# VectorE writes the lower rotary queries ahead of the lower latent queries; TensorE's FFN loop takes two tiles a pass

## The chip, the core and the metric

One Trainium2 chip, one of its NeuronCores. The metric is the device time of one execution in microseconds. The core's engines run streams of their own and meet only at semaphores: TensorE (PE, its weight loads PEld), VectorE (DVE), ScalarE (ACT), GpSimd (POOL) and SyncE (SP), which here issues DMAs.

## What is computed

A cross-attention layer with compressed queries and keys, then a gated FFN with ternary weights and 8-bit activations, on 4 x 512 rows of 512 numbers:

```python
x = x + _L0_xattn_ref(_layernorm(x), ctx_2048, itok_BxS_0_1023, W_kvc, W_dq, W_uq, W_qr, W_uk, W_kr, W_uv, W_o)
x = x + _L0_ffn_ref(_layernorm(x), gate_w, gate_b, val_w, val_b, out_w, out_b)
# attention: 16 heads of 128, rotary part of 64, scale 1/sqrt(192)
scores = (einsum(q_nope, k_nope) + einsum(q_rope, k_rope)) * scale
good = (k_ids <= seg) & (k_ids >= seg - 8)        # seg: the row's segment id
out = softmax(where(good, scores, -1e30)) @ v @ W_o
# FFN, hidden size 2048; bit_linear rounds x to 8 bits by row and w to -1, 0, 1 times a mean
bit_linear(silu(bit_linear(x, gate)) * bit_linear(x, val), out_w)
```

## The kernel before

The rows are sorted by segment id at the start and cut into T = 16 tiles of 128. A tile's rows see at most NARROW = 96 keys in these inputs, so the branch W == 1 of the program runs on every engine, with one key window a tile (NU = NG = 4 turns a tile, HU = 4 heads a turn). Each engine then runs phase1 (attention, tile by tile) and phase2 (FFN, tile by tile).

Queries are kept in two 16-bit parts, a high and a low one, in two buffers that alternate by turn. The latent part of four heads goes to q16 (tile ql, 128 x 512 elements a part) and the rotary part to qr16 (tile qrt, 128 x 256 a part).

**One turn of phase1, W == 1.** It is counted U = 4 i + u for tile i and turn u.

- TensorE (tile, lines 579 to 600): scores (L528 to L555, first matmul L540, last L553), then project for the next turn's four heads (rotary L514 to L516 into ps_qb, latent L523 to L525 into ps_qa), in turn 2 also the next tile's latent_q, then out_proj of the turn before last (L575), mix of the last turn (L564), and in turn 1 a transposition of the next tile's x. Scores of turn U wait for the exponentials of turn U - 1, then for ql_ready, then for qr_ready, and in a tile's first turn then for win_ready and keys_in.
- DVE (tile, lines 1478 to 1550): the row maximum of the scores (L1486) and its scaling (L1489), rope_mul for the next turn's queries (L1449, L1453: tA and tB from PSUM), in turn 1 norm (L1307), in turns 2 and 3 key work, the reciprocal of the sums (L1517), in turn 0 statistics of the next tile (to L1303), then latent_low (L1432) and rope_low (L1440) for the next turn, in turn 2 q_low (L1325, L1326), then latent_out (L1460).
- ACT: four exponentials (L878), the high latent part (L841, semaphore lat_hi), weight work (L901 or L860, L867), the high part of the probabilities (L853), and the copy of the mixed values (L847).
- POOL: rope_add for the next turn (L1056: tA = tA + tB; L1059: the high rotary part, semaphore rope_hi), then the probabilities' scaling (L1087), then their low part (L1091).

latent_low writes the low latent part from q16's high part, in SBUF, and ps_qa, in PSUM; it waits for lat_hi and gives ql_ready. rope_low writes the low rotary part from qr16's high part and tA, both in SBUF; it waits for rope_hi and gives qr_ready.

**phase2.** TensorE's ffn(t) (L677) runs gate_val for the first half of the hidden units (bias matmuls L648, then L653), down for tile t - 2's second half (L665), gate_val for the second half, turn_xq for the next tile (L635, L636), and down for tile t - 1's first half. ACT applies SiLU (L941) and rounds h (L947, L950), DVE multiplies (L1635) and takes maxima (L1627). SP turns the rounded h by DMA. gate_val waits for DVE's products (h_ready) of the chunks whose PSUM banks it writes. ACT's and DVE's loops already take two tiles a pass, since their buffers alternate; TensorE's loop takes one, for t = 2 to 14.

Of the kernel before, what the change touches and what calls it, by code (L numbers as in the profile page):

```python
# [49 lines left out]
T = TOK // P  # L50
# [12 lines left out]
def wait(eng, sem, value):  # L63

    if not (isinstance(value, int) and value <= 0):
        eng.wait_ge(sem, value)


def build(nc, x, ctxT, itok, itokT, cs, cosn, sinn, wkvc, wdq, uqT, ukT, uvT, wo, qr, kr, gate, val, outw,
# [3 lines left out]
    with ctx:  # L73
# [309 lines left out]
        def _(pe):  # L383
# [293 lines left out]
            def ffn(t, behind=2, last=False):  # L677
                if behind:
                    gate_val(t, 0)
                if behind == 2:  # L680
                    down(t - 2, 1)
                if behind:
                    gate_val(t, 1)
                if not last:
                    turn_xq(t + 1)
                if behind == 1:
                    pe.wait_ge(S["out_added"], T)
                if behind:
                    down(t - 1, 0)

            def phase2():

                ffn(0, behind=0)
                ffn(1, behind=1)
                with pe.Fori(2, T - 1) as t:
                    ffn(t)
                ffn(T - 1, last=True)
                down(T - 2, 1)
                turn_last()
                down(T - 1, 0, last=True)  # L700
                down(T - 1, 1, last=True)
# [486 lines left out]
        def _(dve):  # L1188
# [192 lines left out]
            def phase1(W):  # L1381
# [6 lines left out]
                def first_key(i):  # L1388
                    if W == 1:
                        return dve.value_load(off_i[0:1, bass.ds(i, 1)], min_val=0, max_val=TOK - NARROW)  # L1390
                    return (i // 4) * LK
# [36 lines left out]
                def latent_low(i, g):  # L1428

                    G = i * NG + g  # L1430
                    dve.wait_ge(S["lat_hi"], G + 1)
                    nc.vector.scalar_tensor_tensor(out=q16[g % 2][:, 1, :, :], in0=q16[g % 2][:, 0, :, :], scalar=lsc,  # L1432
                                                   in1=ps_qa[:, :].rearrange("p (h n) -> p h n", h=GH),
                                                   op0=ALU.mult, op1=ALU.subtract).then_inc(S["ql_ready"], 1)

                def rope_low(i, g):

                    G = i * NG + g
                    dve.wait_ge(S["rope_hi"], G + 1)
                    nc.vector.scalar_tensor_tensor(out=qr16[g % 2][:, 1, :, :], in0=qr16[g % 2][:, 0, :, :], scalar=LOW, in1=tA[:, :, :],  # L1440
                                                   op0=ALU.mult, op1=ALU.subtract).then_inc(S["qr_ready"], 1)
# [36 lines left out]
                def tile(i, first=False, last=False):  # L1478
                    for u in range(NU):
                        U, g = i * NU + u, u // W  # L1480
                        sc3 = ps_s[u % 2][:, 0:HU * KW].rearrange("p (j n) -> p j n", j=HU)
                        p3 = pr[u % 2][:, 0:HU * KW].rearrange("p (j n) -> p j n", j=HU)
                        ends = u == NU - 1 and not last
                        off = first_key(i + 1) if ends and W > 1 else None
                        dve.wait_ge(S["sc_done"], U + 1)
                        nc.vector.tensor_reduce(mx[u % 2][:, :], sc3, AX.X, ALU.max).then_inc(S["max_done"], 1)  # L1486
                        dve.wait_ge(S["max_done"], U + 1)
                        if W == 1:
                            nc.vector.tensor_scalar(nm[u % 2][:, :], mx[u % 2][:, :], nsexp, None, ALU.mult).then_inc(S["nm_done"], 1)  # L1489
                        else:  # L1490
                            nc.vector.tensor_tensor(p3, sc3, mx[u % 2][:, :].unsqueeze(2).to_broadcast([P, HU, KW]),
                                                    ALU.subtract).then_inc(S["sub_done"], 1)
                        if ends and W > 1:
                            windows(i + 1, off)
                        if u == 1 and not last and W > 1:
                            norm(i + 1, S["rstd_ready"], S["xn_ready"])
                        if u == 1 and last:
                            dve.wait_ge(S["xt_done"], T)
                            norm_x(0)
                            quant_x(0)  # L1500
                        if u == NU - 1 and last:
                            norm_x(1)
                        if W == 1 and g < NG - 1:
                            rope_mul(i, g + 1)
                        elif W == 1 and not last:
                            rope_mul(i + 1, 0)
                        if W == 1 and ends:
                            take_keys(i + 1)
                        if W == 1 and u == 1 and not last:
                            norm(i + 1, S["rstd_ready"], S["xn_ready"])  # L1510
                        if W == 1 and u == 2 and not last:
                            stage_low(i + 1)
                        dve.wait_ge(S["exp_done"], U + 1)
                        if W > 1:
                            nc.vector.tensor_reduce(sm[u % 2][:, :], p3, AX.X, ALU.add).then_inc(S["sum_done"], 1)
                            dve.wait_ge(S["sum_done"], U + 1)
                        nc.vector.reciprocal(rc[u % 2][:, :], sm[u % 2][:, :]).then_inc(S["rec_done"], 1)  # L1517
                        if u % W == 0 and W > 1:
                            if g < NG - 1:
                                rope_mul(i, g + 1)  # L1520
                            elif not last:
                                rope_mul(i + 1, 0)
                        if u == 0 and first:
                            dve.wait_ge(S["x_ld"], 16 * (T - 1))
                        if u == 0 and not last:
                            wait(dve, S["xt_done"], i + 1)
                            stats(i + 1, S["bn_done"], S["aggr_done"], S["veps_done"])
                        if last and u in (0, 2):
                            stats(u // 2, S["bn2"], S["aggr2"], S["veps2"])
                        if W == 1 and g < NG - 1:  # L1530
                            latent_low(i, g + 1)
                            rope_low(i, g + 1)
                            if g == 2 and not last:
                                q_low(i + 1)
                        elif W == 1 and not last:
                            latent_low(i + 1, 0)
                            rope_low(i + 1, 0)
                        p_low(U, u % 2)
                        if not (first and u == 0):
                            latent_out(U - 1, (u - 1) % 2)  # L1540
                        if u == 0 and W > 1:
                            keys_low(i)
                        if u == 1 and not first:
                            add_out(i - 1, S["op_done"], i * NU)
                        if u == W and not last:
                            x_low(i + 1)
                        if u % W == 0 and g == 2 and not last and W > 1:
                            q_low(i + 1)
                        if u % W == 0 and g == 2 and last:
                            scale_x(0)  # L1550
# [112 lines left out]
            def ffn(t, par, ended=2, turn=True, norms=True):  # L1663
                if turn:
                    quant_x(t + 1)
                if ended:
                    chunk(t, par, 0)
                    chunk(t, par, 1)
                max_h(t, par, 1)
                if ended == 2:  # L1670
                    finish(t - 2)
                if ended:
                    scale_o(t - 1)
                if norms:
                    stats(t + 2, S["bn2"], S["aggr2"], S["veps2"])
                chunk(t, par, 2)
                chunk(t, par, 3)
                max_h(t, par, 3)
                if not ended:
                    add_out(T - 1, S["op_last"], 1)  # L1680
                if turn:
                    scale_x(t + 1)
                quant_h(t)
                if norms:
                    norm_x(t + 2)
# [88 lines left out]
```

## Time and profile before

| | |
|---|---|
| median of 3 runs | 743.7 us (743.66 to 745.13) |
| profiled execution | 746.28 us, its span 744.5 us |
| TensorE matmuls | busy 683.5 us (92% of the span) |
| VectorE | 575.0 us (77%) |
| ScalarE | 508.1 us (68%) |
| GpSimd | 346.8 us (47%) |

The busy time of an engine is the sum of its instructions without their overlap; semaphore waits, registers and branches are not in it. The attention loop fills the span from about 94 us to 540 us, the FFN the rest. TensorE's granted clock is at its full level in both. An instruction's row gives its start, its duration, and behind it in brackets how long its engine had idled and who released it. Neighbouring instructions of one engine can overlap by 0.08 us on DVE and 0.16 us on TensorE in these records, since the next starts while the last drains.

### The profile page before, as it was taken

The page shows a single profiled execution, that of the slowest core. Times are in us where ns is not written, and L with a number is a line of the kernel's source. Part 1 is how long each engine was busy: PE and PEld are TensorE (multiplying, and loading weights), DVE is VectorE, ACT ScalarE, POOL GpSimd, SP SyncE. Part 2 cuts the span into 40 slices and gives each one's busy share as a digit, 9 for nine tenths or more (in the row PEclk, how much of TensorE's full clock was granted, in tenths as well). Part 3 has the DMA queues.
Part 4 walks back from the last instruction along what each step waited for, and adds up shares of the span by engine and source line. Part 5 has one row for each costly group of instructions (what it writes and reads, how often), then busy time and mean ns, then how long its engine had stood idle before and what let it go on. Part 6 is the DMA issues. An engine that isn't in the chain of part 4 may idle for free.

```text
span 744.5 us, 17565 instructions
## 1 busy us (share of the span) xinstructions
PE 683.5 (92%) x5800; PEld 420.1 (56%) x5818; DVE 575.0 (77%) x1347; ACT 508.1 (68%) x1177; POOL 346.8 (47%) x568
## 2 busy tenths in 40 slices
PE   5976869999999999899999999999899999999994
PEld 2444356676676676676766776776544444444442
DVE  4644877988888888878878978978768888888862
ACT  3688566666666666667877877877747767667671
POOL 2054155565565555554565565555323343442421
PEclk9955999999999999999999999999999999999998
DMA  9976025434334324324344344343213222232231
GB/s 320 335 264 225 1 37 119 86 94 121 90 85 127 104 65 130 110 56 116 54 130 113 61 123 113 62 122 114 44 29 72 57 70 64 63 85 56 70 64 54
DMA packets 121155, 76.40 MB, mean 103 GB/s; under 512 B 103456, under 2 KB 106656, under 8 KB 120992
## 3 DMA queue, kind: packets, MB, share of 16 engines
q1 hardware_dynamic: 117792, 65.50, 34.4%
q0 software_dynamic: 3328, 10.49, 4.4%
q8 instruction: 15, 0.25, 0.1%
q14 instruction: 20, 0.16, 0.1%
HBM read 47.08 MB, written 4.19 MB: 69 GB/s over the span
## 4 chain that ended last, share of the span: by engine, by line
PE 35%; issue 19%; POOL 17%; ACT 13%; DVE 11%; DMA 3%; POOLq 0%; ACTq 0%; DVEq 0%; SPq 0%
PE bank L653 14%; PE bank L665 6%; POOL tA L1056 4%; POOL pr_all L1087 4%; POOL qrt L1059 3%; PE bank L575 3%; ACT pr_all L878 3%; ACT win L847 2%; PE bank L391 2%; PE bank L484 2%; DVE mx L1486 2%; POOL cs_sb L1030 2%; DVE tB L1453 2%; DVE win L1460 2%; ACT psplit L739 1%
## 5 line engine op out<-in xcount | busy, mean ns | idle before, releaser
L575 PE MATMUL bank<-vo,win 128*128 128x512 f16 x768 | 176.2, 379 | 0.3 <-DVE win L1460 0.2
L878 ACT ACTIVATE pr_all<-bank,nm,factors 128x96 f32<-128x96 f32 x256 | 107.0, 428 | 93.0 <-DVE nm L1489 93.0
L575 PEld LDWEIGHTS bank<-vo,win 128*128 128x128 f16 x768 | 73.1, 98 | 76.6 <-DVE win L1460 0.5
L653 PE MATMUL bank<-tern,xnT 128*128 128x512 bf16 x496 | 112.6, 379 | 2.3 <-issue 2.2
L1056 POOL TENSOR_TENSOR tA<-tA,tB 128x256 f32<-128x256 f32 x64 | 49.9, 780 | 137.8 <-DVE tB L1453 137.8
L1460 DVE TENSOR_TENSOR win<-bank,win 128x512 f16<-128x512 f32 x64 | 44.3, 692 | 58.6 <-ACT win L847 58.6
L1091 POOL TENSOR_TENSOR psplit<-pr_all,psplit 128x384 f16<-128x384 f32 x64 | 58.6, 916 | 49.0 <-ACT psplit L853 49.0
L653 PEld LDWEIGHTS bank<-tern,xnT 128*128 128x128 bf16 x512 | 47.4, 98 | 60.2 <-issue 7.2
L523 PE MATMUL bank<-qcs,projw 128*128 128x128 f16 x768 | 75.7, 220 | 0.0
L1635 DVE SCALAR_TENSOR_TENSOR vo<-bank,small,vo 128x512 f32<-128x512 f32 x64 | 46.6, 749 | 26.5 <-ACT vo L941 15.4
L665 PE MATMUL bank<-tern,vo 128*128 128x512 bf16 x254 | 60.0, 379 | 1.4 <-ACT vo L976 1.0
L1087 POOL TENSOR_TENSOR pr_all<-pr_all,rc 128x384 f32<-128x384 f32 x64 | 52.9, 826 | 11.9 <-DVE rc L1517 11.9
L941 ACT ACTIVATE vo<-bank,small 128x512 f32<-128x512 f32 x64 | 42.1, 681 | 21.2 <-PE bank L653 21.1
L524 PE MATMUL bank<-qcs,projw 128*128 128x128 f16 x256 | 56.4, 220 | 0.0
L525 PE MATMUL bank<-qcs,projw 128*128 128x128 f16 x256 | 56.4, 220 | 0.0
L1453 DVE TENSOR_TENSOR tB<-bank,csT 64x256 f32<-64x256 f32 x128 | 54.0, 422 | 1.7
L564 PE MATMUL bank<-pt_sb,win 96*128 96x512 f16 x192 | 52.0, 379 | 2.6 <-DMA pt_sb<-psplit 2.6
L523 PEld LDWEIGHTS bank<-qcs,projw 128*128 128x128 f16 x768 | 54.3, 99 | 0.0
L853 ACT CAST psplit<-pr_all 128x384 f16<-128x384 f32 x64 | 32.6, 509 | 31.7 <-POOL pr_all L1087 30.8
L550 PE MATMUL bank<-win,ql 128*128 128x96 f16 x768 | 54.0, 207 | 0.0
L947 ACT ACTIVATE vo<-vo,magic,small 128x1024 f32<-128x1024 f32 x30 | 37.1, 1237 | 24.6 <-DVE small L1648 24.6
L553 PE MATMUL bank<-win,qrt 128*128 128x192 f16 x384 | 53.3, 249 | 0.0
(245 smaller groups left out, 1607.7 us busy)
## 6 DMA issues: line engine op xcount, KB each, us to landing
stage<-in_gate SPq DMA_DIRECT2D x16, 512.0 KB, 4.1
stage<-in_val SPq DMA_DIRECT2D x16, 512.0 KB, 4.8
stage<-in_outw SPq DMA_DIRECT2D x16, 512.0 KB, 5.7
tern<-in_wo SPq DMA_DIRECT2D x1, 4096.0 KB, 25.4
vo<-in_ctxT SPq DMA_DIRECT2D x3, 1024.0 KB, 11.4
stage<-in_uqT SPq DMA_DIRECT2D x1, 1536.0 KB, 15.9
x_all<-in_itok SPq DMA_DIRECT2D x1, 1024.0 KB, 5.4
vo<-in_ctxT SPq DMA_DIRECT2D x4, 256.0 KB, 6.8
```

Of the source, the lines that this page charges most:

```text
L523: nc.tensor.matmul(o, uqk1[:, w, h, :], qcs[:, 0, q, :], start=(w + q == 0), stop=False)
L524: nc.tensor.matmul(o, uqk2h[:, h, :], qcs[:, 1, 1, :], start=False, stop=False)
L525: mm = nc.tensor.matmul(o, uqk2l[:, h % 8, :], qcs[:, 1 + h // 8, 0, :], start=False, stop=True)
L575: mm = nc.tensor.matmul(ps_out[:, :], ol[u % 2][:, q, j, :], vo[:, h, w, :], start=(h + w + q == 0), stop=(h == H - 1 and w == 1))
L653: mm = nc.tensor.matmul(ps[half][:, :], xqT[:, k, :], w[:, k, c * 512:(c + 1) * 512], start=False, stop=(k == KD - 1))
L665: mm = nc.tensor.matmul(ps_o[:, :], hqT[:, k, :], tern_o[:, k, :], start=(k == 0), stop=(k == FK - 1))
L878: ins = nc.scalar.activation(pr[u % 2][:, j * KW:(j + 1) * KW], ps_s[u % 2][:, j * KW:(j + 1) * KW], ACT.Exp, scale=sexp, bias=nm[u % 2][: ...
L1056: nc.gpsimd.tensor_tensor(tA[:, :, :], tA[:, :, :], tB[:, :, :], ALU.add).then_inc(S["rope_sum"], 1)
L1087: nc.gpsimd.tensor_tensor(p3, p3, rc[u % 2][:, :].unsqueeze(2).to_broadcast([P, HU, KW]), ALU.mult).then_inc(S["p_ready"], 1)
L1091: nc.gpsimd.tensor_tensor(psplit[:, 1, :].rearrange("p (j k) -> p j k", j=HU)[:, :, 0:KW], p3, psplit[:, 0, :].rearrange("p (j k) -> p j k ...
L1453: ins = nc.vector.tensor_tensor(tB[here, :, :], ps_qb[there, 0:n * P].rearrange("p (j n) -> p j n", j=n), csT[there, 1, :].unsqueeze(1).to ...
L1460: nc.vector.tensor_tensor(ol[r][:, 1, :, :], ps_ol[:, 0:HU * P].rearrange("p (j n) -> p j n", j=HU), ol[r][:, 0, :, :], ALU.subtract).then ...
```

## The change

In DVE's tile, rope_low is called ahead of latent_low, for both the turns inside a tile and the last turn, which prepares the next tile's first queries. The first pair, ahead of tile 0, keeps its order. In TensorE's phase2 the loop over t = 2 to 14 becomes a loop over i = 1 to 6 with the tiles 2 i and 2 i + 1, and tile 14 follows it outside.

```diff
@@ -692,8 +692,10 @@
 
                 ffn(0, behind=0)
                 ffn(1, behind=1)
-                with pe.Fori(2, T - 1) as t:
-                    ffn(t)
+                with pe.Fori(1, T // 2 - 1) as i:
+                    ffn(2 * i)
+                    ffn(2 * i + 1)
+                ffn(T - 2)
                 ffn(T - 1, last=True)
                 down(T - 2, 1)
                 turn_last()
@@ -1528,13 +1530,13 @@
                         if last and u in (0, 2):
                             stats(u // 2, S["bn2"], S["aggr2"], S["veps2"])
                         if W == 1 and g < NG - 1:
+                            rope_low(i, g + 1)
                             latent_low(i, g + 1)
-                            rope_low(i, g + 1)
                             if g == 2 and not last:
                                 q_low(i + 1)
                         elif W == 1 and not last:
+                            rope_low(i + 1, 0)
                             latent_low(i + 1, 0)
-                            rope_low(i + 1, 0)
                         p_low(U, u % 2)
                         if not (first and u == 0):
                             latent_out(U - 1, (u - 1) % 2)
```

## Rows read from the trace of the kernel before

**Rows 1.** Stretches: from:to, length, busy us (instructions) of each engine, clock, DMA share, GB/s.
```profile
257.24:284.98 27.74, 27.04 (x290) 18.93 (x289) 23.23 (x53) 18.55 (x58) 16.20 (x25) 1.00 0.37 99
...
577.50:589.10 11.60, 11.41 (x61) 5.02 (x61) 9.66 (x24) 7.95 (x10) 4.33 (x9) 1.00 0.30 69
...
566.00:577.50 11.50, 11.34 (x61) 5.00 (x61) 9.66 (x24) 7.94 (x10) 4.36 (x9) 1.00 0.35 71
```

**Rows 2.** Order of time, turn 0 to turn 1: start, us, engine, line, operation.
```profile
264.58 0.83 POOL L1087 TENSOR_TENSOR pr_all<-pr_all,rc 128x384 f32<-128x384 f32 x1
...
264.86 0.74 DVE L1432 SCALAR_TENSOR_TENSOR ql<-ql,factors,bank 128x512 f16<-128x512 f16 x1
265.51 0.42 DVE L1440 SCALAR_TENSOR_TENSOR qrt<-qrt,tA 128x256 f16<-128x256 f16 x1
...
266.08 0.32 PE L540 MATMUL bank<-mask,identb 128*128 128x384 bf16 x1
...
266.94 0.69 DVE L1460 TENSOR_TENSOR win<-bank,win 128x512 f16<-128x512 f32 x1 [1.01 <-ACT win L847]
```

**Rows 3.** Order of time, turn 1 to turn 2.
```profile
270.51 0.68 POOL L1059 TENSOR_TENSOR qrt<-tA,factors 128x256 f16<-128x256 f32 x1
...
270.78 0.75 DVE L1432 SCALAR_TENSOR_TENSOR ql<-ql,factors,bank 128x512 f16<-128x512 f16 x1
271.15 0.82 POOL L1087 TENSOR_TENSOR pr_all<-pr_all,rc 128x384 f32<-128x384 f32 x1
271.44 0.82 DVE L1440 SCALAR_TENSOR_TENSOR qrt<-qrt,tA 128x256 f16<-128x256 f16 x1
...
272.59 0.33 PE L540 MATMUL bank<-mask,identb 128*128 128x384 bf16 x1
```

**Rows 4.** Order of time, turn 2 to turn 3.
```profile
279.02 0.71 DVE L1432 SCALAR_TENSOR_TENSOR ql<-ql,factors,bank 128x512 f16<-128x512 f16 x1
279.18 0.83 POOL L1087 TENSOR_TENSOR pr_all<-pr_all,rc 128x384 f32<-128x384 f32 x1 [0.51 <-DVE rc L1517]
...
279.66 0.63 DVE L1440 SCALAR_TENSOR_TENSOR qrt<-qrt,tA 128x256 f16<-128x256 f16 x1
...
280.43 0.32 PE L540 MATMUL bank<-mask,identb 128*128 128x384 bf16 x1
```

**Rows 5.** Order of time, turn 3 to the next tile's turn 0.
```profile
285.78 0.83 POOL L1087 TENSOR_TENSOR pr_all<-pr_all,rc 128x384 f32<-128x384 f32 x1
...
285.86 1.02 DVE L1440 SCALAR_TENSOR_TENSOR qrt<-qrt,tA 128x256 f16<-128x256 f16 x1
...
287.23 0.32 PE L540 MATMUL bank<-mask,identb 128*128 128x384 bf16 x1 [0.56 <-DVE qrt L1440]
```

**Rows 6.** Order of time, turn 1: DVE's norm beside POOL's sum.
```profile
269.66 1.06 DVE L1307 TENSOR_SCALAR xn<-x_all,mv,rstd 128x512 f32 x1
269.72 0.72 POOL L1056 TENSOR_TENSOR tA<-tA,tB 128x256 f32<-128x256 f32 x1 [0.54 <-DVE tB L1453]
```

**Rows 7.** Order of time: the maxima of turns 1 to 3, end of turn 3's scores.
```profile
267.55 0.55 DVE L1486 TENSOR_REDUCE mx<-bank 128x4 f32<-128x384 f32 x1
...
274.98 0.55 DVE L1486 TENSOR_REDUCE mx<-bank 128x4 f32<-128x384 f32 x1
...
281.35 0.41 PE L553 MATMUL bank<-win,qrt 128*128 128x192 f16 x3
...
281.98 0.55 DVE L1486 TENSOR_REDUCE mx<-bank 128x4 f32<-128x384 f32 x1
```

**Rows 8.** Order of time, FFN: mid-tile, and the end of a pass.
```profile
639.76 1.41 DVE L1635 SCALAR_TENSOR_TENSOR vo<-bank,small,vo 128x512 f32<-128x512 f32 x2 [1.07 <-ACT vo L941]
...
641.31 0.40 PE L648 MATMUL bank<-brow,sxT 32*128 32x512 bf16 x4
...
645.38 1.89 PE L665 MATMUL bank<-tern,vo 128*128 128x512 bf16 x8
647.21 0.40 PE L648 MATMUL bank<-brow,sxT 32*128 32x512 bf16 x4
```

## Prediction

> **What bounds the kernel now.** I first read the shares of the engines: TensorE is busy for 92% of the span, so most of what delays a matmul comes out at the end, and most of what shortens another engine does not. Next I read the stretches. In the attention loop a steady tile takes 27.74 us and TensorE is busy for 27.04 of them [rows 1]; what it idles, it idles mainly ahead of the scores of a turn (L540), and it is DVE's two writes of the low halves, L1432 and L1440, that it waits for. In the FFN loop a tile takes 11.60 us, 11.41 of them busy, and in the loop's first pass 11.50 [rows 1]. So both parts of the change lie beside a nearly full TensorE, and the question is which wait of TensorE ends later or earlier.
>
> Then I followed one attention tile in order of time, turn by turn, with four things in each turn: where POOL's L1087 runs, when DVE's L1432 and L1440 run, when L540 starts, and when DVE's next row maximum (L1486) starts. The tile from 257.24 to 284.98 stands for tiles 1 to 6 and 8 to 14, whose times repeat within 0.2 us or so.
>
> **A hidden resource: L1440 does not run beside POOL.** L1440 has the same shape in every turn, and yet takes 0.42, 0.82, 0.63 and 1.02 us in the four [rows 2 to 5]. It takes 0.42 where POOL has finished [rows 2]. In the others it ends 0.28, 0.28 and 0.27 us after POOL's L1087 ends, whatever its own start: 272.26 after 271.97, 280.29 after 280.01, 286.88 after 286.61 [rows 3 to 5]. So it stands still until L1087 is through, and then needs 0.28 us more. DVE's L1307 shows the same: it starts 0.06 us ahead of POOL's L1056, ends 0.28 after it, and takes 1.06 us [rows 6]. L1432, which reads one operand from PSUM, takes 0.71 to 0.75 us, 0.75 where it lies half under L1087 [rows 3] and 0.74 in turn 0 [rows 2], most of it under L1087. It is hardly held up.
>
> This is why the order matters. Now L1432 runs first, under L1087, and uses up the time in which L1440 could do nothing. After the change L1440 stands at the head of DVE's queue, blocked by L1087, and L1432 is queued behind it though nothing but its place holds it. The scores wait for both.
>
> **Part 1, the swap.** In each turn the same two instructions remain, with the same semaphores. I place them anew: L1440 ends 0.28 after L1087, L1432 starts 0.08 before that end (as neighbours on DVE do here) and takes 0.75. L540 follows the later of the two by 0.15 in turns 0 and 1 of a tile, by 0.35 at the tile's start, where two more semaphores are waited for behind them (win_ready, keys_in) [rows 2, 5]. TensorE waits for ql_ready first and for qr_ready second. Today the last to come is the one waited for last; after, a wait still stands behind it. Its price is 0 to 0.10 us ((0.35 - 0.15) / 2 for a wait); I take 0.10, since that is measured in this loop.
>
> - Scores of turn 1: L1087 ends at 265.41, L1440 at 265.69, L1432 at 266.36, L540 at 266.60 instead of 266.08: +0.52 [rows 2].
> - Scores of turn 2: 271.97, 272.25, 272.92, and L540 at 273.17 instead of 272.59: +0.58. L1440 cannot get in ahead of L1087, since rope_hi comes at 271.19 and L1087 has started at 271.15 [rows 3].
> - Scores of the next tile: 286.61, 286.88, 287.55, L540 at 288.00 instead of 287.23: +0.77 [rows 5]. Here too L1087 stands right behind L1059, whose end is rope_hi, on POOL.
> - Scores of turn 3: here rope_hi is early, and L1440 would be issued at 279.02, 0.16 ahead of L1087 at 279.18 [rows 4]. If it gets in first it ends near 279.44 and both are done by 280.15, well before TensorE is free; if L1087 gets in first, both are done at 280.96 and L540 comes at 281.20, measured from the same start of the turn.
>
> The delays do not simply add, since between turns the chain runs through DVE's maximum. I carry them, as shifts against the tile of before, with 0 at its first scores. Scores take 1.33 us (280.43 to 281.76) [rows 4, 7]. Turn 1's scores at +0.52 end at 267.93, and L1486 follows at 267.97 instead of 267.55, where it now starts because L1460 is done: +0.42 [rows 2, 7]. The chain of that turn (maximum, exponential, reciprocal) moves with it, so turn 2's scores are at +0.42 + 0.58 = +1.00. They end before L1486 starts at 274.98 anyway [rows 7], so that maximum moves only by what its own chain does, some +0.42. TensorE itself is back to back up to turn 3: scores at about +0.97; they end at 282.73, L1486 at 282.77 instead of 281.98: +0.79 [rows 7]. With the 0.77 of the tile's start the next tile begins +1.56 later.
>
> Bounds: without the 0.10 for the wait behind, the same walk gives +0.42, +0.32, +0.80, +0.77, +0.59 and +1.26. If L1087 goes first in turn 2 as well, the scores of turn 3 come at +1.19, the maximum at +1.01 and the next tile at +1.78. At this point a rule and a row differ. [rows 6] show a DVE instruction that began 0.06 us ahead of POOL's and still lost; 0.16 is a longer lead, so the row doesn't decide it. The Trainium skill, page "SBUF — State Buffer", section "SBUF: two separate sides", says that the pair of ports that the two engines share is locked for a whole instruction by whichever starts first. By that rule a tile would cost 1.56, by the row 1.78; on the blocking itself the trace agrees with it, with the 0.28 us above.
>
> I take 1.5 us a tile. It counts in 13 full tiles (1 to 6, 8 to 14): 19.5 us. Tiles 0, 7 and 15 count less: tile 0 begins with other waits, between 7 and 8 TensorE waits for the weights' means (L611 to L614), a chain that starts behind L1460 and swallows the 0.77, and tile 15 prepares no further queries in its last turn. An estimate of 0.9 each from the steps above gives 2.8. Part 1 is +22.3 us, from 13 x 1.26 + 2 = 18 to 13 x 1.78 + 3 = 26.
>
> What else the swap touches: DVE's next instruction, L1460, waits for ACT's copy and starts at 266.94 in turn 0 [rows 2]; L1432 would end at 266.36, so it costs nothing. q_low, behind the pair in turn 2, keeps its place. The first pair, before tile 0, stands at L1558 and L1559 and is not edited. POOL and the DMA queues issue the same in the same order. The path for wide key windows doesn't run.
>
> **Part 2, TensorE's FFN loop.** It removes seven of thirteen passes' ends (thirteen passes become six) and moves tile 14 behind the loop; matmuls, order and waits stay. At a pass's end there is nothing to win that the trace shows: the last matmul of down ends at 647.27 and the next tile's L648 starts at 647.21, overlapped as neighbours inside a pass are [rows 8]. The only gap is in mid-tile: L648 at 641.31 follows the end of DVE's second L1635 (641.17) by 0.14 [rows 8]. The tile's 11.60 are set there, by the round trip through ScalarE and DVE, and the change leaves that alone. So I cost it at 0. Below: were the 0.10 us between 11.60 and 11.50 won in 12 tiles, -1.2. Above: a fetch or register work at the six ends of a larger body of at most 0.2 us each, the part of the 0.35 in [rows 5] not explained by the 0.15 of the other turns, +1.2, and the first 0.1 of each would be absorbed by the wait in mid-tile.
>
> **The rivals.**
> (A) The two engines don't exclude each other as I read it, or L1440 gets in anyway. Then it takes 0.42 everywhere and the pair ends at 265.95, 272.3 and 286.97; L540 moves by 0 to 0.1, 0 and +0.09 to +0.19. That is 0 to 0.4 us a tile, 0 to +5 us in all, some 746. Three end times 0.28 us behind L1087 speak against it.
> (B) The shifts are absorbed: slack that I don't see, in turn 1 or at the tile's start, takes up half, 0.4 to 1.0 us a tile, +6 to +14 us, some 754. For it speaks that two of my delays rest on a wait being the last one; against it that TensorE's idle time is 0.7 us a tile in all.
> (C) Not slower: the swap costs nothing because L1440 at the head gets the port ahead of L1087 in every turn, and the FFN loop gains. The price is that of the loop: if the pass's end or the register work before waits delays the mid-tile start, all that a tile has over its busy time could go, 0.19 x 12 = -2.3 us, to 741. It decides from where TensorE's gap in mid-tile is its own sequencer's and not DVE's; the 0.14 us in [rows 8] is the length of the other semaphore hand-overs, which speaks against it. The Trainium skill's page "Runtime: NRT & Kernel Launch", section "Instruction fetch mechanics", says that a taken branch out of the window of loaded code stalls for a fetch. By that rule fewer ends would be a gain; the passes' ends of this trace show no gap.
> (D) The change does nothing to the order that runs, since another branch of the program is taken: no; L1432 and L1440 run in every turn [rows 2 to 5], and only this branch has them. I leave it no more than the small middle.
>
> **The numbers.** The profiled execution took 746.28 us, its span 744.5; 746.28 + 22.3 = 768.6. It was 0.35% above the median of the runs, 743.7, on which the same sum gives 766.0. Chances: forecast 0.76 (760 to 771), B 0.10, A 0.08, C 0.05 (not all of it over 0.2%), D 0.01. The range takes in the forecast's bounds and the upper part of B: 754 to 772. A measurement of this kernel tells some 0.2% (1.5 us) from no change: faster by more 0.03, within 0.04, slower by more 0.93.
>
> **What would show it.** In the changed kernel's trace: L1440 1.0 us or longer in three turns of four (issued at once, released 0.28 us behind L1087), in turn 2 0.42 or 1.2; L1432 unchanged near 0.75 and now the one that L540 waits for; L540's idle time from 0.7 to about 2.2 us a tile; a tile of 29.0 to 29.5 us; the FFN tile 11.6. L1440 at 0.42 beside a running L1087 would refute me, as would a tile below 28.2 us. Most at risk are the wait behind (0.3 us a tile) and who wins in turn 2.

## The result, and the profile after

The changed kernel takes 758.24 us (median of 6 runs, 757.45 to 758.76) against 744.41 us for the one before on the same chip: a ratio of 1.0183, 95% interval 1.0172 to 1.0194. It is slower by 13.8 us. The profiled execution took 758.45 us, its span 756.6.

Part 1 of the page of the changed kernel, engines' busy time and share. Lines of the code lie two further on than before from L695 on, so L1434 is the latent write (L1432 before), L1442 the rotary write (L1440), L1089 POOL's scaling (L1087), L1488 the maximum (L1486).

```profile
PE 688.5 (91%) x5818; PEld 422.1 (56%) x5818; DVE 584.9 (77%) x1347; ACT 508.3 (67%) x1177; POOL 347.2 (46%) x568
```

Stretches of the changed kernel, columns as in [rows 1]: one attention tile, from the start of its first scores to the next tile's, and one FFN tile.

```profile
265.00:293.48 28.48, 26.95 (x293) 18.91 (x290) 23.62 (x53) 18.49 (x57) 16.15 (x25) 1.00 0.38 98
...
589.98:601.58 11.60, 11.58 (x63) 5.05 (x63) 9.65 (x24) 7.94 (x10) 4.33 (x9) 1.00 0.35 70
```

From first scores to first scores the attention tile takes 28.48 us. The same tile took 27.62 before, by the starts of L540 in order of time, so it is 0.86 longer; in tiles 9 to 14 it is 28.48 against 27.72 in the mean, 0.76 longer, and tile 8 takes 29.86 against 29.06. The FFN tile is 11.60 as before. From tile 0's first scores to the last turn's, the attention loop took 441.44 us before and 455.17 after: +13.7, as much as the whole difference of 13.8. From the last turn's first matmul to the end it was 209.0 us before and 208.7 after. The setup ahead of it ended 1.3 us earlier in this one execution of the changed kernel than in that of the kernel before, though nothing in it is edited; the two spans therefore differ by only 12.1.

How TensorE waited, by releaser (engine, line, waited for: us in total, times, longest), of the changed kernel from 90 to 550 us. Before, the same list had 13.6 us in 18 waits, for L1440. Within the tile, by TensorE's gaps ahead of L540, the idle time rose from 0.71 us (0.56, 0.12 and 0.03) to 1.52 (0.98, 0.43 and 0.11).

```profile
PE bank L540 <- DVE ql L1434: 27.5, 32, 3.5
```

Order of time in the changed kernel: turns 3, 0, 1 and 2 of one tile, the counterparts of [rows 5], [rows 2], [rows 3] and [rows 4], each with its L540.

```profile
262.65 0.83 POOL L1089 TENSOR_TENSOR pr_all<-pr_all,rc 128x384 f32<-128x384 f32 x1
262.73 1.03 DVE L1442 SCALAR_TENSOR_TENSOR qrt<-qrt,tA 128x256 f16<-128x256 f16 x1 [0.65 <-POOL qrt L1061]
263.68 0.73 DVE L1434 SCALAR_TENSOR_TENSOR ql<-ql,factors,bank 128x512 f16<-128x512 f16 x1
264.65 0.32 PE L540 MATMUL bank<-mask,identb 128*128 128x384 bf16 x1 [0.98 <-DVE ql L1434]
...
269.61 0.83 POOL L1089 TENSOR_TENSOR pr_all<-pr_all,rc 128x384 f32<-128x384 f32 x1
269.90 0.82 DVE L1442 SCALAR_TENSOR_TENSOR qrt<-qrt,tA 128x256 f16<-128x256 f16 x1
270.64 0.73 DVE L1434 SCALAR_TENSOR_TENSOR ql<-ql,factors,bank 128x512 f16<-128x512 f16 x1
271.44 0.34 PE L540 MATMUL bank<-mask,identb 128*128 128x384 bf16 x1 [0.43 <-DVE ql L1434]
...
276.42 0.82 POOL L1089 TENSOR_TENSOR pr_all<-pr_all,rc 128x384 f32<-128x384 f32 x1
276.50 1.03 DVE L1442 SCALAR_TENSOR_TENSOR qrt<-qrt,tA 128x256 f16<-128x256 f16 x1 [0.42 <-POOL qrt L1061]
277.45 0.73 DVE L1434 SCALAR_TENSOR_TENSOR ql<-ql,factors,bank 128x512 f16<-128x512 f16 x1
278.24 0.34 PE L540 MATMUL bank<-mask,identb 128*128 128x384 bf16 x1
...
284.28 0.39 DVE L1442 SCALAR_TENSOR_TENSOR qrt<-qrt,tA 128x256 f16<-128x256 f16 x1
284.43 0.92 POOL L1089 TENSOR_TENSOR pr_all<-pr_all,rc 128x384 f32<-128x384 f32 x1 [0.51 <-DVE rc L1519]
284.59 0.73 DVE L1434 SCALAR_TENSOR_TENSOR ql<-ql,factors,bank 128x512 f16<-128x512 f16 x1
285.90 0.33 PE L540 MATMUL bank<-mask,identb 128*128 128x384 bf16 x1
```

Three things are to be seen. "Hand-over" is used below for the time from the end of the DVE write that L540 waits for to the start of L540. First, the rotary write ends 0.28 us behind POOL's scaling in three turns (263.76 after 263.48, 270.72 after 270.44, 277.53 after 277.24), and the latent write follows. Second, in the last group the rotary write started 0.15 us ahead of POOL, kept its 0.39 us, and it was POOL's instruction that grew from 0.83 to 0.92. Third, L540 follows the latent write by 0.06 us (271.37 to 271.43, 278.18 to 278.24), by 0.24 at the tile's start (264.41 to 264.65), where before it followed the rotary write by 0.15 and 0.35.

### The profile page after: what moved, and what is told of

Same layout as the page of the kernel before. It is cut to its first block, busy times and chain, and to the rows that moved or that the text cites. A ratio compares the mean times of both kernels' runs of the same rounds, so it can differ in the third digit from the quotient of the medians.

```text
span 756.6 us, 17552 instructions
## 1 busy us (share of the span) xinstructions
PE 688.5 (91%) x5818; PEld 422.1 (56%) x5818; DVE 584.9 (77%) x1347; ACT 508.3 (67%) x1177; POOL 347.2 (46%) x568
## 4 chain that ended last, share of the span: by engine, by line
PE 41%; issue 19%; POOL 17%; DVE 11%; ACT 9%; DMA 1%; POOLq 1%; DVEq 0%; ACTq 0%; SPq 0%
PE bank L653 15%; PE bank L665 7%; POOL tA L1058 5%; PE bank L575 4%; POOL qrt L1061 4%; POOL pr_all L1089 4%; PE bank L391 2%; POOL cs_sb L1032 2%; DVE tB L1455 2%; PE bank L484 2%; PE bank L444 2%; DVE qrt L1442 2%; ACT win L849 2%; PE bank L648 1%; DVE win L1462 1%
## 5 line engine op out<-in xcount | busy, mean ns | idle before, releaser
L653 PE MATMUL bank<-tern,xnT 128*128 128x512 bf16 x512 | 116.1, 380 | 0.0
L1442 DVE SCALAR_TENSOR_TENSOR qrt<-qrt,tA 128x256 f16<-128x256 f16 x64 | 52.6, 821 | 17.5 <-POOL qrt L1061 17.5
L1089 POOL TENSOR_TENSOR pr_all<-pr_all,rc 128x384 f32<-128x384 f32 x64 | 54.1, 846 | 12.3 <-DVE rc L1519 12.3
```

The source lines that it names most:

```text
L653: mm = nc.tensor.matmul(ps[half][:, :], xqT[:, k, :], w[:, k, c * 512:(c + 1) * 512], start=False, stop=(k == KD - 1))
L1089: nc.gpsimd.tensor_tensor(p3, p3, rc[u % 2][:, :].unsqueeze(2).to_broadcast([P, HU, KW]), ALU.mult).then_inc(S["p_ready"], 1)
```

## The experiments

**The two parts apart.** The first run has the swap alone, the second the loop alone.

```diff
-                            latent_low(i, g + 1)
                             rope_low(i, g + 1)
+                            latent_low(i, g + 1)
...
-                            latent_low(i + 1, 0)
                             rope_low(i + 1, 0)
+                            latent_low(i + 1, 0)
```

> VectorE's two calls are swapped, TensorE's FFN loop is as before. Theory 1, the swap costs everything because the rotary write stands still until POOL's scaling of the probabilities ends and the latent write is queued behind it: as slow as the full change, ratio 1.016 to 1.020, 757 to 760 us, an attention tile of 28.5 us. Rival, half of the cost is the larger loop body in the FFN: ratio 1.007 to 1.012.

```diff
-                with pe.Fori(2, T - 1) as t:
-                    ffn(t)
+                with pe.Fori(1, T // 2 - 1) as i:
+                    ffn(2 * i)
+                    ffn(2 * i + 1)
+                ffn(T - 2)
```

> Only TensorE's FFN loop takes two tiles a pass. Theory 1: no difference, ratio 0.999 to 1.001, FFN tile 11.60 us, since DVE's product sets the start in mid-tile. Rival, loop ends or code loading matter: a ratio outside 0.998 to 1.002, with a gap ahead of L648 at the end of a pass that differs from the -0.07 us of before.

The swap alone gives 1.0175 (1.0158 to 1.0192), the loop alone 0.999 (0.9979 to 1.000). So the swap carries the cost, and the loop costs nothing that can be told; a gain of up to 0.2% is not excluded, but the FFN tile is 11.60 us in all the traces, with one tile a pass or two. Mid-tile and the end of a pass in the changed kernel, order of time, the counterparts of [rows 8]:

```profile
652.14 1.41 DVE L1637 SCALAR_TENSOR_TENSOR vo<-bank,small,vo 128x512 f32<-128x512 f32 x2 [1.07 <-ACT vo L943]
...
653.69 0.40 PE L648 MATMUL bank<-brow,sxT 32*128 32x512 bf16 x4
...
657.77 1.89 PE L665 MATMUL bank<-tern,vo 128*128 128x512 bf16 x8
659.59 0.40 PE L648 MATMUL bank<-brow,sxT 32*128 32x512 bf16 x4
```

The bias matmuls still come 0.14 us behind DVE's product (653.55) and 0.07 before down's recorded end (659.66), as before.

**The order of TensorE's waits.** Two runs exchange them, on the changed kernel and on the one before.

```diff
-                        pe.wait_ge(S["ql_ready"], G + 1)
                         pe.wait_ge(S["qr_ready"], G + 1)
+                        pe.wait_ge(S["ql_ready"], G + 1)
```

> The full change, and TensorE's scores wait for qr_ready first and ql_ready second, so that the semaphore that comes last is again the one waited for last. Theory H1, the hand-over of 0.06 us instead of 0.15 (0.24 instead of 0.35 at a tile's start) comes from the place of the wait: it goes back to 0.15 and 0.35, a tile is 0.2 to 0.3 us longer, ratio 1.021 to 1.025. Theory H2, it comes from the instruction that signals: 0.06 and 0.24 stay, ratio 1.017 to 1.020. My forecast's theory H3, a wait behind the last to come costs up to 0.10 us: a tile gets 0.2 to 0.3 us shorter, ratio 1.012 to 1.016.

> The kernel before, with only TensorE's two waits exchanged: qr_ready, which comes last here, is waited for first. H1 (a last-coming semaphore is handed over faster where it isn't the last wait): hand-over 0.06 and 0.24 us, some 0.1 us saved at the two places of a tile that wait for it, ratio 0.995 to 0.999. H2 (the signalling instruction decides): 0.15 and 0.35 stay, ratio 0.999 to 1.001. H3 (a wait behind costs): up to 0.1 us longer, ratio 1.001 to 1.004.

The first gives 1.0219 (1.0204 to 1.0235) over the kernel before, 0.36% of the kernel's time more than the change itself; its tile is 28.73 us against 28.48. The second gives 0.9967 (0.9954 to 0.998), faster than before. Order of time, turn 0's writes and turn 1's L540, first in the changed kernel with the exchange:

```profile
243.11 0.83 POOL L1089 TENSOR_TENSOR pr_all<-pr_all,rc 128x384 f32<-128x384 f32 x1
243.40 0.82 DVE L1442 SCALAR_TENSOR_TENSOR qrt<-qrt,tA 128x256 f16<-128x256 f16 x1
244.14 0.73 DVE L1434 SCALAR_TENSOR_TENSOR ql<-ql,factors,bank 128x512 f16<-128x512 f16 x1
245.02 0.32 PE L540 MATMUL bank<-mask,identb 128*128 128x384 bf16 x1 [0.52 <-DVE ql L1434]
```

and then in the kernel before with the exchange:

```profile
236.13 0.74 DVE L1432 SCALAR_TENSOR_TENSOR ql<-ql,factors,bank 128x512 f16<-128x512 f16 x1
236.79 0.42 DVE L1440 SCALAR_TENSOR_TENSOR qrt<-qrt,tA 128x256 f16<-128x256 f16 x1
237.26 0.34 PE L540 MATMUL bank<-mask,identb 128*128 128x384 bf16 x1
```

Behind the same latent write that had 0.06 us, the hand-over is now 0.15 (244.87 to 245.02), and behind the same rotary write that had 0.15 it is 0.05 (237.21 to 237.26). So inside the loop the hand-over goes with the order of the two waits and not with the signalling instruction. H1 holds; H2 and H3 fall.

**A fulfilled wait behind.** The kernel before with one wait added:

```diff
                         pe.wait_ge(S["ql_ready"], G + 1)
                         pe.wait_ge(S["qr_ready"], G + 1)
+                        pe.wait_ge(S["ql_ready"], G + 1)
```

> The kernel before with a second wait for ql_ready, long fulfilled, behind the wait for qr_ready. Theory (the place of the wait decides, not the semaphore): L540 follows L1440 by 0.06 us in turn 0, as with the exchange; at a tile's start a third wait stands behind, 0.35 to 0.45; ratio 0.998 to 1.001. Rival (an added wait only costs): 0.15 becomes 0.24, ratio 1.002 to 1.005.

The ratio is 1.0008 (0.9999 to 1.0017). The hand-over is 0.10 us in front of turn 1's scores, against 0.15. At a tile's start it is 0.29 to 0.31 in tiles 1 to 7 and 0.41 to 0.42 in tiles 10 to 14, where the kernel before has 0.34 to 0.40 in all of them. TensorE's attention is two loops with the same tile in each, and these are the first loop's tiles and the second's. Order of time, the starts of tile 6 and of tile 12 (line numbers one further on):

```profile
258.17 1.02 DVE L1441 SCALAR_TENSOR_TENSOR qrt<-qrt,tA 128x256 f16<-128x256 f16 x1
259.49 0.32 PE L541 MATMUL bank<-mask,identb 128*128 128x384 bf16 x1 [0.56 <-issue]
...
428.62 1.02 DVE L1441 SCALAR_TENSOR_TENSOR qrt<-qrt,tA 128x256 f16<-128x256 f16 x1
430.06 0.34 PE L541 MATMUL bank<-mask,identb 128*128 128x384 bf16 x1 [0.65 <-issue]
```

An added, fulfilled wait makes the start earlier, but by 0.05, not by 0.09, and the whole kernel is not faster: most of the first loop's tiles are some 0.05 us shorter, and the second's some 0.05 longer in the mean. The expected 0.35 to 0.45 at the tile's start holds in the second loop and not in the first. The waits are the same in both, so something besides their order has a part in the hand-over; what it is stays open.

**POOL's long instruction taken away.** POOL scales 8 of each head's 96 columns; most probabilities stay unscaled. First without, then with the swap.

```diff
-                        nc.gpsimd.tensor_tensor(p3, p3, rc[u % 2][:, :].unsqueeze(2).to_broadcast([P, HU, KW]),
+                        nc.gpsimd.tensor_tensor(p3[:, :, 0:8], p3[:, :, 0:8], rc[u % 2][:, :].unsqueeze(2).to_broadcast([P, HU, 8]),
                                                 ALU.mult).then_inc(S["p_ready"], 1)
```

> The kernel before, but POOL's scaling of the probabilities (L1087) does only 8 of each head's 96 columns, which leaves most probabilities unscaled. It takes the long POOL instruction away from beside L1440. Theory 1: L1440 no longer stands still, about 0.42 us in all turns; the probabilities' way through ACT and the transposition is earlier too, so the kernel is faster than before by 0.5 to 2.5%. It is the base for the next run.

> The swap on top of the shortened scaling (same part left out). Theory 1, the swap's price is the standing still behind L1087 with the latent write queued behind it: with nothing to stand behind, the swap costs 0 to 0.2 us a tile, at most 0.4% over the run with the shortened scaling alone. Rival, the price is that of the order itself (the rotary write needs POOL's rope_hi, which comes later than ACT's part, or the wait order on TensorE): most of the 1.8% stays between the two runs.

The ratios to the kernel before are 0.9852 (0.9837 to 0.9867) and 0.9933 (0.9911 to 0.9954), medians 733.98 and 740.86 us: the swap costs 6.9 us, 0.94% of 733.98, though L1440 is held up by no more than some 0.03 us. I had expected at most 0.4%. Tile 6 goes from 26.88 to 27.36 us: the time from turn 3's scores to the next tile's grows by 0.54 (6.26 to 6.80), and 0.08 is won ahead of turn 1's. Turn 3's writes and the next tile's L540, order of time, without the swap:

```profile
226.16 0.75 DVE L1432 SCALAR_TENSOR_TENSOR ql<-ql,factors,bank 128x512 f16<-128x512 f16 x1
226.17 0.61 POOL L1059 TENSOR_TENSOR qrt<-tA,factors 128x256 f16<-128x256 f32 x1 [0.16 <-POOL tA L1056]
226.74 0.24 POOL L1087 TENSOR_TENSOR pr_all<-pr_all,rc 128x32 f32<-128x32 f32 x1
226.83 0.43 DVE L1440 SCALAR_TENSOR_TENSOR qrt<-qrt,tA 128x256 f16<-128x256 f16 x1
...
227.61 0.32 PE L540 MATMUL bank<-mask,identb 128*128 128x384 bf16 x1
```

with it, and then turn 0 with it:

```profile
228.76 0.61 POOL L1059 TENSOR_TENSOR qrt<-tA,factors 128x256 f16<-128x256 f32 x1 [0.16 <-POOL tA L1056]
229.34 0.24 POOL L1087 TENSOR_TENSOR pr_all<-pr_all,rc 128x32 f32<-128x32 f32 x1
229.41 0.45 DVE L1440 SCALAR_TENSOR_TENSOR qrt<-qrt,tA 128x256 f16<-128x256 f16 x1 [0.65 <-POOL qrt L1059]
229.78 0.73 DVE L1432 SCALAR_TENSOR_TENSOR ql<-ql,factors,bank 128x512 f16<-128x512 f16 x1
...
230.75 0.32 PE L540 MATMUL bank<-mask,identb 128*128 128x384 bf16 x1 [0.56 <-DVE ql L1432]
...
236.00 0.41 DVE L1440 SCALAR_TENSOR_TENSOR qrt<-qrt,tA 128x256 f16<-128x256 f16 x1
236.33 0.74 DVE L1432 SCALAR_TENSOR_TENSOR ql<-ql,factors,bank 128x512 f16<-128x512 f16 x1
237.13 0.34 PE L540 MATMUL bank<-mask,identb 128*128 128x384 bf16 x1
```

With POOL's instruction short, the rotary write does take 0.41 to 0.45 us beside or behind it: the standing still is POOL's doing. Yet in turn 3 DVE idles 0.65 us for L1059, the high rotary part, and only then writes both. Without the swap the latent write filled just these 0.65 us. So in turn 3 the late rotary part is enough for the loss: with POOL's long instruction taken away the loss stays. In the changed kernel POOL's L1089 holds the rotary write up there as well (1.03 us). That this alone would be enough in turn 3, with an early rotary part, is argued and not tested. In turn 0 the swap no longer costs anything here (6.38 us to turn 1's scores, against 6.46 without it), and neither in turn 1 (6.53 against 6.52), so there the loss needs POOL's long instruction.

**Turn by turn.** On the kernel before, the swap in turn 2, in turn 3, or in turns 0 and 1 alone. For the first and the last, with (2,) or (0, 1):

```diff
-                            latent_low(i, g + 1)
-                            rope_low(i, g + 1)
+                            for low_part in ((rope_low, latent_low) if g in (2,) else (latent_low, rope_low)):
+                                low_part(i, g + 1)
```

> The kernel before, with the swap in turn 2 of each tile alone, where rope_hi is early. Theory 1: L1440 starts 0.15 us ahead of L1087, keeps the ports and takes about 0.4 us, the pair is done 0.2 us sooner, L1087 takes 0.9 instead of 0.83; TensorE gains at most the 0.19 us by which it isn't back to back ahead of turn 3's scores, but DVE's next maximum waits for ACT: ratio 0.996 to 1.000. Rival, every swap costs: 1.003 to 1.006.

> The swap in turn 3 alone (for the next tile's first scores), the others as before. Theory 1: L1440 stands behind L1087 and L1432 behind it, L540 comes 0.55 us later at each tile's start, all of it on the path: 0.5 to 0.6 us a tile, ratio 1.009 to 1.012. Rival, the delays absorb each other and the sum of the parts is larger than the whole: above 1.014. Rival, a delay at one place is taken back at the next gap of TensorE: below 1.006.

The one for turn 3 has only the second half of the swap's diff.

> The swap in turns 0 and 1 alone. Theory: 0.3 us a tile, what the full swap's 0.86 leaves beside the 0.55 of turn 3, all of it from standing behind L1087; ratio 1.005 to 1.008. Rival, the parts overlap: 1.009 or more.

Turn 2 alone: 1.000 (0.9991 to 1.0009). Turn 3 alone: 1.0102 (1.0087 to 1.0118), a tile of 28.16 us, +0.54. Turns 0 and 1: 1.0077 (1.0058 to 1.0095), a tile of 27.93, +0.31. The excesses add up, 0 + 0.0102 + 0.0077 = 0.018, as do the tiles, 0.54 + 0.31 = 0.85 of 0.86. Turn 2 alone, order of time:

```profile
249.98 0.39 DVE L1440 SCALAR_TENSOR_TENSOR qrt<-qrt,tA 128x256 f16<-128x256 f16 x1
250.14 0.92 POOL L1087 TENSOR_TENSOR pr_all<-pr_all,rc 128x384 f32<-128x384 f32 x1 [0.51 <-DVE rc L1517]
250.29 0.73 DVE L1432 SCALAR_TENSOR_TENSOR ql<-ql,factors,bank 128x512 f16<-128x512 f16 x1
251.22 0.33 PE L540 MATMUL bank<-mask,identb 128*128 128x384 bf16 x1
```

The pair is done 0.2 us sooner and L540 0.17 us earlier than in the kernel before, counted from the start of the reciprocal (1.33 against 1.50). It is given back at the next tile's start, whose gap ahead of L540 grows from 0.56 to 0.72.

**A version that beats both.** The kernel before with the waits for the keys and the mask, which arrive early, in front, and the last-coming, qr_ready, in the last place but one:

```diff
-                    if s == 0:
-                        pe.wait_ge(S["ql_ready"], G + 1)
-                        pe.wait_ge(S["qr_ready"], G + 1)
                     if u == 0:
                         pe.wait_ge(S["win_ready"], i + 1)
                         if W == 1:
                             pe.wait_ge(S["keys_in"], i + 1)
+                    if s == 0:
+                        pe.wait_ge(S["qr_ready"], G + 1)
+                        pe.wait_ge(S["ql_ready"], G + 1)
```

> The kernel before with TensorE's waits ahead of the scores in another order: win_ready and keys_in first, then qr_ready, then ql_ready. Theory (a wait behind the one that comes last takes 0.09 us, but the first of them is free and even saves 0.09, since the last wait rides on the matmul's own instruction): L540 follows L1440 by 0.06 us in all turns, also at a tile's start, where it was 0.35: 0.3 to 0.4 us a tile saved in all, ratio 0.991 to 0.995. Rival (the 0.24 at a tile's start is something else, a loop's end or the wait for the mask): as with the exchange of two waits alone, 0.996 to 0.998.

741.74 us against 745.48 for the kernel before in the same session, a ratio of 0.995 (0.9936 to 0.9964). At a tile's start, order of time:

```profile
228.54 0.83 POOL L1087 TENSOR_TENSOR pr_all<-pr_all,rc 128x384 f32<-128x384 f32 x1
228.63 1.01 DVE L1440 SCALAR_TENSOR_TENSOR qrt<-qrt,tA 128x256 f16<-128x256 f16 x1
...
229.70 0.34 PE L540 MATMUL bank<-mask,identb 128*128 128x384 bf16 x1 [0.22 <-DVE qrt L1440]
```

The hand-over is 0.06 us (229.64 to 229.70) instead of 0.35, and the tile 27.33 us (to 257.03) instead of 27.62.

This holds in the loops' tiles only. Tile 15 stands outside them, and there the numbers waited for are constants, where in a loop they are worked out from its counter. Order of time, its start in the kernel before and in this run:

```profile
511.52 1.02 DVE L1440 SCALAR_TENSOR_TENSOR qrt<-qrt,tA 128x256 f16<-128x256 f16 x1
512.75 0.32 PE L540 MATMUL bank<-mask,identb 128*128 128x384 bf16 x1 [0.51 <-issue]
...
508.19 1.02 DVE L1440 SCALAR_TENSOR_TENSOR qrt<-qrt,tA 128x256 f16<-128x256 f16 x1
509.47 0.32 PE L540 MATMUL bank<-mask,identb 128*128 128x384 bf16 x1 [0.64 <-DVE qrt L1440]
```

With the order of before the hand-over is 0.21 us there and not 0.35, and with the new order it is 0.26: in this place the new order costs 0.05.

## Why the prediction was right, and where not

Right: the sign, the place (the swap, not the loop), that the latent write becomes what L540 waits for, and the FFN at 0 with its tile at 11.60 us. The measured 758.2 us lie in the range of 754 to 772, but below the likeliest case's own 760 to 771: the 22.3 us were 13.8. That they lie in it is owed to the upper part of rival B, which the range took in, and not to the forecast's own sum. Three of its signs missed too: a tile of 29.0 to 29.5 us (28.48), TensorE's idle time of 2.2 us a tile (1.52), and L1440 at 1.0 us or more in three turns (in two; in turn 0 it starts only 0.29 behind POOL's scaling and takes 0.82). Taken by the forecast's steps:

- **The ends of the two writes** came as placed. Counted from the start of the reciprocal, the latent write was forecast to end 2.51 us on at the tile's start, 2.65 for turn 1 and 2.28 for turn 2; it ends at 2.50, 2.62 and 2.27. In turn 2, the forecast's open question, the rotary write with its lead of 0.15 us went first. So it did in all 75 such cases of these traces, with leads of 0.15 to 0.16, while L1307, with leads of 0.05 to 0.06 over L1056, was held up in all 195; nothing lies between, so where it turns was not measured. The Trainium skill, page "SBUF — State Buffer", section "SBUF: two separate sides", says that of the two engines the one whose instruction starts first has the shared pair of ports for the whole of it. The 75 cases agree with it; the 195 do not, if the recorded start is what counts.
- **The wait behind is the step that failed.** It said that a wait behind the last to come costs 0.10 us. In the loops' tiles it saves 0.09 to 0.11: hand-overs of 0.06 and 0.24 instead of the 0.25 and 0.45 that it used, 0.2 us too much at three places of a tile. The two runs with exchanged waits show it. The forecast had read 0.15 with none behind and 0.35 with two behind as a straight line; but one behind gives 0.06 and three give 0.24. Two more at a tile's start cost 0.18 to 0.20, one more saves 0.09 to 0.11. The 0.20 was not a price of waits as such either: in tile 15 the same two cost 0.06 (0.21 against 0.15).
- **"TensorE itself is back to back up to turn 3" was the second step that failed.** Its gap ahead of turn 3's scores was 0.03 us, and back to back in these records is -0.16. The shift of 0.61 at turn 2's scores is 0.43 at turn 3's. Turn 2's scores were the ones that stood back to back: [rows 3] show 0.33 us behind the rotary write there and not the 0.15 named for that turn, since TensorE came from other work and did not wait.
- With both put right the same walk gives +0.32 at turn 1's scores (then +0.22 for the maximum), +0.61 at turn 2's, +0.42 at turn 3's, +0.25 for the maximum and +0.81 at the next tile's. Measured are +0.32, +0.61, +0.43 and +0.86 (periods of L540's starts 6.79, 6.80, 7.66 and 7.23 us against 6.47, 6.51, 7.84 and 6.80). The 13 full tiles were forecast at 19.5 us; from tile 1's start to tile 7's and from 8's to 15's the loop took 4.8 and 5.4 us more, 10.2. Tiles 0, 7 and 15 took 3.5, forecast 2.8. Tile 8, which the forecast counts among those that repeat within 0.2 us, took 29.06 us before; it grew by 0.80 all the same.
- **The reason given was half of it.** The forecast held that L1440, blocked by L1087, makes the order matter. This is shown for turns 0 and 1 (0.31 us a tile): with L1087 short their loss is gone. In turn 3, the larger part (0.54), the late rotary high part is enough by itself: with L1087 short the period up to the next tile's scores still grows by 0.54. The delay forecast there was right in size, but the reason given for it, the standing still behind L1087, isn't needed for it: that the number fits in this turn is in part luck.
- Rival B named the right amount, +6 to +14 us, and that slack absorbs part of it. The slack was 0.19 us ahead of turn 3's scores; the rest was not slack but a mis-sized hand-over. Rivals A, C and D did not happen.

## What to carry to other kernels

When two independent writes wait for different producers, put first the one whose producer is early, and the one that another engine's instruction doesn't hold up: it fills time that is lost anyway. If the order is fixed, read which other engine's instruction runs at that moment and whether the delay ends a fixed time behind it. The order of the waits ahead of a busy engine's first instruction is worth trying: here the ones fulfilled early in front and the last to come in the last place but one gave 0.5% for no work. It is no rule, since the same order cost 0.05 us in the tile outside the loops. And price a wait from a row with just that order, not by a line through two rows.

## What the runs showed of the hardware

The hand-over from a DVE write to TensorE took, in the loops' tiles, 0.15 us where its semaphore was the last of the waits, 0.06 with one wait behind it, 0.35 with two and 0.24 with three; with a repeated wait as the added one 0.10, and at a tile's start 0.30 or 0.42 by the loop. In tile 15, outside the loops, the same four orders gave 0.15, 0.10 to 0.11, 0.21 and 0.11, 0.26 at its start where the waits for mask and keys were put in front, and with the repeated wait 0.26 ahead of turn 1's scores. So a wait behind the last-coming one made the start earlier by 0.04 to 0.11 in most places, but the number of waits behind doesn't decide by itself, and the larger part of the 0.20 at a tile's start goes with the loop. Two likely causes are argued and not tested: that the last wait is carried by the matmul's own instruction and the others by instructions of their own, and that the loop works out the number for the waits behind at that point. And a DVE instruction with two operands in SBUF lost nothing when it started 0.15 us ahead of POOL's, while POOL's took 0.09 us longer (0.92 against 0.83); L1307, which started 0.05 to 0.06 ahead of L1056, ended 0.28 to 0.30 us behind it.
